# Two recurrent layers: the last turn of layer 0 runs inside the first turn of layer 1, the weight maxima go through TensorE, and the start is reordered

## The edit

The start: loads are waited for in smaller groups, VectorE normalises turn 0 in one pass (GpSimd needed two), ScalarE evacuates the turned square weights in two parts, and in turn 0 the lows of the first dense layer come ahead of the scans. The maxima: three of the seven are taken by ScalarE; the seven columns are turned by TensorE, reduced, put on a diagonal, and spread over all partitions by a product with ones. `scales` moves from behind body 2 to behind body 1. The junction: bodies 16 and 17 of layer 0 are gone as such. `last_hidden` on PE, ACT and DVE does the second dense layer of turn 15 among the first weight batches and the first normalised rows of layer 1; the rest of turn 15 (`feature_sum`, `last_product`, `last_gate`, `last_turn`, `last_sum`), the later batches and `matrices` are put into body 0 of layer 1. Weights are turned in six batches of three blocks over the banks q_W, not over two banks in batches of four. The buffers of layer 1 that are written late in its first turn now overlay layer 0's; those written early lie behind them.

```diff
+        prod = tile(1, [P, RC, N])
...
+        yb = tile(1, [P, IC, N])
+        xcl = tile(1, [P, IC, N], F16)
+        assert used[1] >= used[0]
         u = tile(1, [P, IC, N])
...
+        WB = 3
+        q_W = (b_V, b_RX, b_V, b_F, b_V, b_F)
...
@@ GpSimd
-            normalise(0, "a_")
+            spread_of_rows(0, "a_")
-                g.partition_all_reduce(amax[:, :], amax[:, :], P, bass.bass_isa.ReduceOp.max).then_inc(sem["absmax_all"], 1)
-            bodies(pool, layer0, {1: constants, G - 1: lambda: spread_of_rows(0)})
+            bodies(pool, layer0, {G - 1: lambda: spread_of_rows(0, "b_")})
@@ ScalarE
@@ ScalarE, called in layer0 for f == 1 behind ek
+            def bounds():
+                actv.wait_ge(sem["wb_loaded"], WB_ALL)
+                for i, w, at in ((I_UP, up_n..., 0), (I_RW, rw_n[:, :], UC * P), (I_DT, wdt[:, :], (UC + 1) * P)):
+                    a.activation(absw[0:w.shape[0], at:at + w.shape[1]], w, ACT.Abs,
+                                 accum_out=amax[0:w.shape[0], i:i + 1]).then_inc(sem["absmax_ready"], 1)
@@ ScalarE, behind body 15
+            def last_hidden():
+                high(1, G - 1, 0)
+                high(1, G - 1, 1)
+                up_high(0)
+                high(1, G - 1, 2)
+                turned_high(0)
+                high(1, G - 1, 3)
+                up_high(1)
+            def last_gate():
+                actv.wait_ge(sem["a_f"], G)
+                actv.wait_ge(sem["a_gp"], G - 1)
+                a.activation(thf[:, :], b_F[:, :], ACT.Tanh, scale=c3[:, 2:3]).then_inc(sem["a_thf"], 1)
@@ ScalarE, layer1 (n == 0, behind res_silu(1))
+                    up_high(2)
+                    last_gate()
@@ VectorE
+            normalised(0, "a_")
...
@@ VectorE, called in layer0 for f == 1 between the two scans
+            def largest():
+                dve.wait_ge(sem["absmax_turned"], 1)
+                link(v.tensor_reduce(amx[0:NSC, :], b_S[0:NSC, 0:P], AX.X, ALU.max))
+                v.tensor_scalar(adiag[0:NSC, :], ident[0:NSC, 0:NSC], amx[0:NSC, 0:1], None,
+                                ALU.mult).then_inc(sem["absmax_diag"], 1)
             def scales():
+                dve.wait_ge(sem["absmax_spread"], 1)
+                v.tensor_copy(amax[:, :], b_RX[:, 0:NSC]).then_inc(sem["absmax_all"], 1)
-            bodies(dve, layer0, {0: magnitudes, 2: scales, G - 1: matrices, G: turned_matrices})
+            def last_hidden():
+                row_stats(0) ... row_moments(sem["b_stat"])
+                halves(w_inH[:, :], w_inL[:, :], w_in[:, :], col(wsc, I_IN)).then_inc(sem["prep_in"], 1)
+                v.reciprocal(rec[:, 0:N // 2], wk[:, 0:N // 2])
+                normalised(0, "b_")
+                v.tensor_tensor(xs_of(m - 1), xs_of(m - 1), b_RX[:, :], ALU.add).then_inc(sem["a_x1"], 1)
+                v.reciprocal(rec[:, N // 2:], wk[:, N // 2:]).then_inc(sem["a_rec"], 1)
+                low(1, m, 2)
+                turned_low(0)
+                low(1, m, 3)
+                up_low(0)
+                up_low(1)
+            bodies(dve, layer0, {0: magnitudes, 1: scales}, last=G)
+            last_hidden()
@@ VectorE, layer1 (n == 0)
                         conv(f, k, tap)
+                    up_low(2)
+                    last_gate()
                     normalised(f + 1, "b_")
+                    last_sum()
...
                     gates(f)
+                    matrices()
+                    down_out(0)
+                    down_out(1)
...
                     turned_low(f + 1, 1 - par, q_D[1])
+                    down_out(2)
@@ TensorE, layer0: behind hidden1(m, 3), and last in the body
+                if isinstance(f, int) and f == 1:
+                    pe.wait_ge(sem["absmax_ready"], NSC)
+                    nc.tensor.transpose(b_S[0:NSC, 0:P], amax[:, :], ident[:, :]).then_inc(sem["absmax_turned"], 1)
+                if isinstance(f, int) and f == 1:
+                    mm(b_RX[:, 0:NSC], ones[0:NSC, :], adiag[0:NSC, :]).then_inc(sem["absmax_spread"], 1)
+            def last_hidden():
+                hidden1(m, 0)
+                turn_back(b_RX).then_inc(sem["a_sgT"], 1)
+                hidden1(m, 1)
+                turn_weights(0)
+                hidden1(m, 2)
+                turn_rows(q_T).then_inc(sem["b_xnT"], 1)
+                hidden1(m, 3)
+                turn_weights(1)
@@ TensorE, layer1 (n == 0)
                     residual_in(1)
+                    turn_weights(2)
+                    feature_sum(G - 1)
+                    last_product()
...
                         expert_in(c)
+                    if isinstance(n, int) and n == 0 and c == 1:
+                        last_turn()
+                        turn_weights(UB)
+                        turn_weights(UB + 1)
+                    if isinstance(n, int) and n == 0 and c == UC - 1:
+                        turn_weights(UB + 2)
```

More of the change, by code:

```diff
@@ L279, in at_most, with bodies @@
             return min(n, G) if isinstance(n, int) else n
-        def bodies(eng, body, between={}):
+        def bodies(eng, body, between={}, last=G + 2):
             def peeled(n):
@@ L290, in bodies @@
                 body(n)
-            for n in range(G - 1, G + 2):
+            for n in range(G - 1, last):
                 peeled(n)
@@ L319, in _ @@
                 sp.dma_start(dst, src).then_inc(sem["wq_loaded"], 16)
+            sp.dma_start(*load_k0).then_inc(sem["k0_loaded"], 16)
+            for dst, src in loads_r:
+                sp.dma_start(dst, src).then_inc(sem["wr_loaded"], 16)
             sp.wait_ge(sem["x_loaded"], 16)
@@ L486, in layer0 @@
                     a.activation(xh[:, :], b_T[:, :], ACT.Copy, scale=XS).then_inc(sem["a_xh"], 1)
+                    if isinstance(f, int) and f == 0:
+                        channel_factors()
                 if has(m):
@@ L493, in layer0 @@
                     a.activation(ek[:, :], b_K[:, :], ACT.Exp).then_inc(sem["a_ek"], 1)
+                if isinstance(f, int) and f == 1:
+                    bounds()
                 if has(m):
                     high(1, m, 2)
+                if isinstance(f, int) and f == 0:
+                    for j in range(FC):
+                        high(0, 0, j)
                 if has(f):
@@ L507, in layer0 @@
                     a.activation(thr[:, :], b_RX[:, :], ACT.Tanh, scale=0.5).then_inc(sem["a_thr"], 1)
-                    high(0, f, 0)
+                    if not (isinstance(f, int) and f == 0):
+                        high(0, f, 0)
                     actv.wait_ge(sem["a_thr"], f + 1)
@@ L511, in layer0 @@
                     a.activation(sr[:, :], thr[:, :], ACT.Copy, scale=0.5, bias=0.5).then_inc(sem["a_sr"], 1)
-                    high(0, f, 1)
-                    high(0, f, 2)
-                    high(0, f, 3)
+                    if not (isinstance(f, int) and f == 0):
+                        high(0, f, 1)
+                        high(0, f, 2)
+                        high(0, f, 3)
                 if has(m):
@@ L629, in layer1 @@
                     res_silu(1)
+                if isinstance(n, int) and n == 0:
+                    up_high(2)
+                    last_gate()
+                if has(f):
                     conv_silu(0)
@@ L690, in links, with normalised @@
                 dve.wait_ge(sem["chain"], steps[0])
-            dve.wait_ge(sem["wa_loaded"], WA_ALL)
+            dve.wait_ge(sem["mix_loaded"], 16)
             v.tensor_scalar(tch[:, 3:4], chan[:, 2:3], -1.0, 1.0, ALU.mult, ALU.add).then_inc(sem["mix_ready"], 1)
+            def normalised(n, ph):
+                dve.wait_ge(sem[ph + "rstd"], n + 1)
+                after(dve, sem[ph + "xnT"], n)
+                for j in range(J):
+                    last = v.tensor_scalar(xn[:, j, :], x_all[:, bass.ds(n * N + j * P, P)], mv[:, j, 0:1],
+                                           rstd[:, j:j + 1], ALU.subtract, ALU.mult)
+                last.then_inc(sem[ph + "xn"], 1)
+            normalised(0, "a_")
             dve.wait_ge(sem["signs_ready"], 1)
@@ L705, in _ @@
[L705 to L711, removed]
@@ L727, in layer0 @@
                                            ALU.mult, ALU.add).then_inc(sem["a_xm"], 1)
+                    if isinstance(f, int) and f == 0:
+                        v.scalar_tensor_tensor(xl[:, :], b_T[:, :], XS, xh[:, :], ALU.mult,
+                                               ALU.subtract).then_inc(sem["a_xl"], 1)
+                        signed_weights()
                     if ahead:
@@ L732, in layer0 @@
                         dve.wait_ge(sem["bn_done"], f + 2)
-                    after(dve, sem["a_z0"], FC * f)
-                    v.scalar_tensor_tensor(xl[:, :], b_T[:, :], XS, xh[:, :], ALU.mult, ALU.subtract).then_inc(sem["a_xl"], 1)
+                    if not (isinstance(f, int) and f == 0):
+                        dve.wait_ge(sem["a_z0"], FC * f)
```

(115 more changed lines are left out.)

239 lines of the change are left out of this document (131 added, 108 removed).

## The program it belongs to

```python
x = L0_attn_x                                    # 32 x 256 x 128, f32
xn = layernorm(x)
# layer 0: attention by exponential decay, gate by three dense layers of signs
xm = xn * time_mix + shifted(xn) * (1 - time_mix)
k, v, r = xm @ Wk.T, xm @ Wv.T, xm @ Wr.T;  k = exp(min(k, 60))
wkv, wk = causal_conv(k * v, w), causal_conv(k, w) + 1e-9
s = (sigmoid(r) * wkv / wk) @ Wo.T
h = relu(s0 * dense(k0, [xn, -xn])) * 2;  h = relu(s1 * dense(k1, h)) * 2
x = x + s * silu(s2 * dense(k2, h))
xn = layernorm(x)
# layer 1: selective scan, gate by a mixture of experts
x_in, res = split(xn @ W_in);  xc = silu(conv4(x_in) + conv_b);  p = xc @ W_x
delta = softplus(p[:16] @ W_dt + b_dt);  Bm, Cm = p[16:32], p[32:]
h_t = h_(t-1) * delta_t + B_t * x_t;  y_t = h_t.sum(states) * C_t
s = (y * silu(res)) @ W_out
up = gelu(xn @ up.T)        # 2 shared and 16 routed experts of width 64
gate = top 4 of softmax(xn @ router_w.T)
x = x + s * silu(down @ (up * gate))
```

## The kernel as it stood

| | |
|---|---|
| median of 3 runs | 714.25 us (711.76 to 715.2) |
| profiled execution, time | 714.81 us |
| its span | 713.0 us |
| PE busy | 643.3 us (90%) |
| DVE busy | 636.2 us (89%) |
| ACT busy | 504.4 us (71%) |
| POOL busy | 281.5 us (39%) |

### One profiled run, no edit

One profiled execution on the slowest core, in us unless ns is written; L12 is line 12 of the kernel. 1 busy time (PEld: TensorE's weight loads), 2 busy tenths in 40 slices (PEclk: granted clock), 3 DMA queues, 4 the chain that ended last, 5 costly groups with the idle time before them and its releaser, 6 DMA issues. The chain is left out here.

```text
span 713.0 us, 10841 instructions
## 1 busy us (share of the span) xinstructions
PE 643.3 (90%) x2711; PEld 306.4 (43%) x2711; DVE 636.2 (89%) x1467; ACT 504.4 (71%) x800; POOL 281.5 (39%) x278
## 2 busy tenths in 40 slices
PE   2796899999999997679999999999999999999985
PEld 1342344444444443324444444444444444444432
DVE  5896999999999998658999999999999999999876
ACT  2463566666666664279788878888797888788874
POOL 6456576677777664013221231223032213312220
PEclk9898999999999999569999999999999999999999
DMA  5431000000000000000000000000000000000000
GB/s 143 115 86 44 0 0 0 0 0 0 0 0 0 0 1 0 1 0 1 0 16 15 1 15 15 15 1 15 15 15 0 15 15 0 15 15 15 0 16 29
DMA packets 10739, 11.29 MB, mean 16 GB/s; under 512 B 4800, under 2 KB 6288, under 8 KB 10720
## 3 DMA queue, kind: packets, MB, share of 16 engines
q1 hardware_dynamic: 9744, 10.73, 5.1%
q0 software_dynamic: 112, 0.33, 0.2%
q10 hardware_dynamic: 864, 0.00, 0.1%
HBM read 6.87 MB, written 4.19 MB: 16 GB/s over the span
## 5 line engine op out<-in xcount | busy, mean ns | idle before, releaser
L1058 PE MATMUL bank<-arena,w 128*128 128x512 f16 x640 | 153.9, 389 | 19.8 <-DVE arena L717 14.1
L1058 PE MATMUL bank<-arena,dnT 128*128 128x512 f32 x288 | 138.6, 592 | 0.0
L613 ACT ACTIVATE arena<-bank,xinv 128x512 f32<-128x512 f32 x144 | 94.9, 687 | 39.0 <-PE bank L1058 38.8
L443 POOL TENSOR_TENSOR arena<-arena 128x512 f32<-128x512 f32 x48 | 59.7, 1274 | 137.8 <-ACT arena L550 137.8
L1058 PEld LDWEIGHTS bank<-arena,w 128*128 128x128 f16 x640 | 63.4, 100 | 98.8 <-issue 24.3
L476 ACT ACTIVATE arena<-bank 128x512 f16<-128x512 f32 x96 | 53.9, 606 | 35.1 <-PE bank L1058 35.1
L433 POOL TENSOR_TENSOR arena<-arena 128x512 f32<-128x512 f32 x16 | 17.1, 1067 | 150.1 <-DVE arena L917 150.1
L1058 PE MATMUL bank<-arena,wsqT 128*128 128x512 f32 x128 | 65.9, 619 | 6.0 <-DVE arena L726 6.0
L1058 PEld LDWEIGHTS bank<-arena,dnT 128*128 128x128 f32 x288 | 53.7, 191 | 35.9 <-issue 21.4
L926 DVE SCALAR_TENSOR_TENSOR arena<-bank,cws,arena 128x506 f32<-128x506 f32 (+1 forms) x96 | 67.1, 740 | 1.1
L717 DVE SCALAR_TENSOR_TENSOR arena<-bank,arena 128x512 f16<-128x512 f32 x96 | 60.2, 670 | 1.7 <-ACT arena L476 0.5
(11 more groups left out here) (208 smaller groups left out, 1519.5 us busy)
## 6 DMA issues: line engine op xcount, KB each, us to landing
x_all<-in_L_attn_x SPq DMA_DIRECT2D x16, 256.0 KB, 2.7
out<-x_all SPq DMA_DIRECT2D x16, 256.0 KB, 2.0
up_n<-in_L_ffn_routed_up SPq DMA_DIRECT2D x1, 512.0 KB, 3.9
dn_n<-in_L_ffn_routed_down SPq DMA_DIRECT2D x1, 512.0 KB, 5.4
wx<-in_L_attn_W_x SPq DMA_DIRECT2D x1, 288.0 KB, 3.0
k_u<-in_L_ffn_k POOLq DMA_DIRECT2D x1, 256.0 KB, 5.1
w_in<-in_L_attn_W_in SPq DMA_DIRECT2D x1, 256.0 KB, 2.7
k_u<-in_L_ffn_k SPq DMA_DIRECT2D x1, 128.0 KB, 5.6
```

The lines of the kernel that those rows point to most:

```text
L443: g.tensor_tensor(prod[:, c, :], act[:, c + 1, :], gate[:, :], ALU.mult).then_inc(sem["b_actp"], 1)
L613: a.activation(act[:, c, :], q_U[(c + 1) % 2][:, :], ACT.Gelu, scale=xinv[:, I_UP:I_UP + 1]).then_inc(sem["b_act"], 1)
L1058: return nc.tensor.matmul(ps, lhsT, rhs, start=start, stop=stop)
```

## Expected

VectorE, nearly always busy in layer 0's steady stretch, was taken as the bound, so its waits count in full. Savings of 7 + 2.5 + 1.7 + 11, about 22 us, gave 692 us, 8 times in 10 between 683 and 700.

## Measured

Faster: a run takes 3.9% less time than it did.

The changed kernel takes 684.81 us (median of 4 runs, 683.87 to 688.59) against 714.25 us (711.76 to 715.2) before: 29.4 us less, ratio 0.961 with a 95% interval of 0.9573 to 0.9647. The profiled execution took 683.87 us, its span is 682.1 us.

The account below looks back on a forecast made before the run.

Parts of the forecast that it names:

- The maxima over partitions: Layer 0's early turns: moving the maximum from GpSimd to TensorE wins 7 us, after about 1 us for the small VectorE instructions.
- The start and the three moved reductions: Kernel beginning: first xm about 2.5 us earlier through fewer waits; three reductions moved to ScalarE win 1.7 us.
- The junction: Between layers, 280 to 320 us: interleaving last and first turns fills VectorE's 14.3 empty us, 11 us counted back.
- two extra table loads of ScalarE: Junction: tanh among the silus may cost ScalarE up to two extra table loads, mostly hidden; no size given.
- The clock: Junction, 280 to 320 us: much of TensorE's work runs at a granted clock of 0.50 to 0.86; no term of its own.
- The other side: Layer 1: new layout or delayed wait slows all sixteen turns by over 1.5 us each, about 718 us; slower 0.02.

## Review

### Why the prediction was right in its direction and short in its size

The forecast was 692 us with a range of 683 to 700; measured were 684.8 us. The main cause of the outcome is idle time of VectorE that the change filled at the junction of the layers: between the turning of turn 15's rows in layer 0 and that of turn 2's rows in layer 1 it was idle for 20.7 us of 79.2 before and for 3.9 us of 61.9 after, with 58 us of work in both. With the junction put back alone, start and maxima kept, the kernel took 703.2 us: 18.4 of the 29.4 us go with the junction, 11.0 with the start and the maxima. In the traces of these two kernels 14.7 of the 18.4 us lie between the two turnings; the rest lies ahead of them and behind them, where the order of work is the same and the granted clock was not.

- **The maxima over partitions, 7 us.** Close, and for the reason given. The forecast took the wait of TensorE and VectorE for GpSimd's next instruction as lost time. With this change alone the kernel took 708.0 us, 6.2 less. The all-reduce of seven columns kept GpSimd from useful work from 46.84 to 59.95 us, though the first input for that work was ready at 46.93. The other engines worked on for some us; then TensorE stood for 5.65 us and VectorE for 6.69. The replacement costs VectorE 0.6 us, not 1. The Trainium skill, page "GPSIMD Engine Reference", section "4.1 Engine selection", names GpSimd as the engine for a reduction along partitions. For a few columns of weights, with TensorE running anyway, this measurement decides for the other way.
- **The start and the three moved reductions, 2.5 + 1.7 us.** The forecast had the first product's input 2.5 us earlier and 1.7 us for the reductions moved to ScalarE. Close in sum: 11.0 less 6.2 leaves 4.8 us, and in this lies also that the scales were worked out one turn earlier. These parts were not separated. The input came 3.3 us earlier, not 2.5.
- **The junction, 11 us.** This is the step that was short: 15 us between the two turnings, 18.4 by the medians. The forecast took VectorE's idle time from 280 to 320 us only, 14.3 us, and kept 11 of it, three quarters, as in-order queues and handoffs would hold some. The stretch in which the pipeline is not full is longer: 2.8 us more were idle ahead of 280 us and 3.6 behind 320, 20.7 in all. The share was near: the new order took 16.8 of the 20.7, four fifths. The total, 29.4 us for a forecast of about 22, still lies inside the range because the other terms were near. Two smaller terms: the forecast allowed for two extra table loads of ScalarE, and both traces have 56 loads; and it gave the clock no price.
- **Which part of the junction does what.** Putting only the inner matrices, some 4 us of VectorE's work, into layer 1's first turn gave 3.8 us (710.4). Keeping only TensorE's clock up, with products that nobody reads, gave 3.5 us by the medians (710.6, ratio 0.9974, interval 0.995 to 0.9999), and VectorE was still busy only 27.6 of 40 us. Both together gave 7.2 (706.9), so 11 of the 18.4 us, or 9.3 between the two turnings, came with the interleaving of turn 15 and of the weights' turning with layer 1's first turn. In the changed kernel, running the rest of turn 15 ahead of layer 1 again cost 4.6 us (689.4), of which 2.5 lie between the turnings. The remaining 6 or 7 were not tried one by one. That they come from the weights turned in batches among turn 15's products, and from layer 1's rows being normalised among turn 15's reciprocals, is what the order of work suggests, and not shown.
- **The clock.** It was named in the forecast as a property of the stretch and had no term in the sum. TensorE paused for 7.9 us before layer 1, was granted 0.50 (1.2 GHz) from 286 to 292 us and 0.62 on the mean from 300 to 320; after, it is at 1.00 (2.4 GHz) throughout, with no dead products needed. What the clock is worth is not a fixed number: keeping it up alone gave 3.5 us, and two kernels with the same order of work at the junction differ by 2.6 us there (79.2 and 76.6) at a mean granted clock of 0.83 and 0.89. The Trainium skill, page "TensorE: Matmul & The Clock Gate", section "What's actually happening", has just these two levels, set by how busy TensorE was lately. The traces agree: products of layer 1 start 0.43 us apart at the low level and 0.22 at the high one.
- **The other side.** A slower turn in layer 1 through the new layout did not come. Turns there are 24.3 to 24.4 us apart after the first few, in the changed kernel and in the one with the old layout.

### What to carry to other kernels

Where a pipeline of turns ends and another begins, count the idle time of the busiest engine from the last full turn of the one to the first full turn of the other, not only in the gap that is seen in the slices. Here 16.8 of 20.7 us were won by putting the pieces of the old loop's end, engine by engine, where the new loop's start waits; a part of that was TensorE's clock, which stays up when the pauses go. Put weight preparation that is needed only in the second turn of a stage into the first. A tiny cross-partition reduction on GpSimd may stop a full pipeline: look at the time between GpSimd's useful instructions on both sides of it, not at the 0.40 us that the profile books for it. And where two kernels are compared by one trace each, look at stretches in which their instructions are the same: here these differed by up to 3 us.

### What the runs showed of the hardware that was not expected

**The all-reduce costs far more than its line.** The profile books 0.40 us for it. Around it GpSimd is idle, with no releaser named, for 5.86 us before and 6.86 us after; its next useful instruction started at 59.95. From the kernel before, with GpSimd's last useful instruction ahead of it and the ScalarE instruction that made GpSimd's next input:

```profile
45.56 1.28 POOL L412 TENSOR_TENSOR arena<-arena 128x512 f32<-128x512 f32 x1
...
46.30 0.63 ACT L476 ACTIVATE arena<-arena 128x512 f16<-128x512 f32 x1
...
52.69 0.40 POOL L424 PARTITION_ALL_REDUCE amax<-amax  x1 [5.86 <-issue]
```

The seven maxima were ready at 28.77 us and the next input at 46.93, so neither is what GpSimd waited for. In its queue the trace has the instruction MODIFY_POOL_CONFIG twice at 46.8, ahead of the all-reduce, and twice at 53.0 and 53.1, ahead of the next elementwise work. All four kernels with the all-reduce have these four, and the four kernels without it have none of them. So the idle time goes with a change of GpSimd's configuration, there and back; that the change takes all of it is not shown by a run of its own.

**The last turn is longer when the clock falls in it.** With the same work to do, the time from the start of the turning of layer 1's turn 2 rows (the mark) to the end of the span was 377.1 us before (713.0 - 335.94), 376.8 in the changed kernel, 377.0 with the maxima alone changed and 377.0 with both single measures of the junction. But it was 378.4 with the inner matrices alone moved, 378.7 with unread products alone, 378.9 with the junction put back and 379.8 with the rest of turn 15 run ahead of layer 1. The last 20 us of this last kernel, and of the changed one:

```profile
667.70:687.70 20.00, 12.72 (x35) 5.23 (x33) 11.91 (x20) 8.16 (x8) 0.00 (x0) 0.82 0.07 26
```

```profile
662.10:682.10 20.00, 12.72 (x38) 5.35 (x36) 11.91 (x21) 10.85 (x12) 0.00 (x0) 0.95 0.07 26
```

The busy time of TensorE and VectorE agrees to a hundredth, and the granted clock does not (0.82 and 0.95). The last product with w_out, the output weights of layer 1, took half as long again where the clock was low. With the rest of turn 15 ahead of layer 1, and then in the changed kernel:

```profile
679.51 2.89 PE L1176 MATMUL bank<-arena,w_out 128*128 128x512 f32 x4 [3.11 <-DVE arena L1096]
```

```profile
675.19 1.98 PE L1177 MATMUL bank<-arena,w_out 128*128 128x512 f32 x4 [3.10 <-DVE arena L1094]
```

The granted clock of the last 20 us was 0.95 or 0.96 in the four kernels that took 377 us from that mark, and 0.80 to 0.93 in the other four. So 1.4 to 3 us of a single trace can be the clock in a half-empty last turn, and a change at the junction is better read ahead of that turn. The Trainium skill, page "TensorE: Matmul & The Clock Gate", section "What's actually happening", says that the moment of the change varies from run to run. The traces agree in so far as the same instructions met different clocks; why the clock fell in one kernel and not in another is not shown here.

**A small instruction can take three times as long beside GpSimd.** VectorE's scaling that makes w0 took 2.09 us before, while GpSimd made w1:

```profile
9.78 2.12 POOL L388 TENSOR_SCALAR w<-k_u,w1c 128x2048 f16<-128x2048 uint8 x1
...
10.08 2.09 DVE L703 TENSOR_SCALAR w<-w0d,w0c 128x512 f16<-128x512 f32 x1
```

In the changed kernel the same instruction took 0.62 us, at 11.88, beside GpSimd's short one of 11.60 to 12.21. A scaling of the same shape with GpSimd idle (that of w_in, at 280.20 of the kernel before) took 0.47. The Trainium skill, page "SBUF — State Buffer", section "Who interferes with whom", tells of a port pair that VectorE and GpSimd share: in the modes in which a VectorE instruction uses two ports, whichever of the two engines issues first keeps the pair for its whole instruction, and the other waits. The traces agree: w0 ended 0.27 us behind GpSimd's instruction before (12.17 for 11.90) and 0.29 behind it in the changed kernel (12.50 for 12.21). No run here varied that alone.
